# A fused mixer, state-space and feed-forward kernel: units 1, 4 and 5 in another order, two chunks' feed-forward moved into the last unit, three comparisons moved to ScalarE

### What is the reference?

```python
def reference(x, txt, ...):
    h = _L0_tok_ref(x, ...)                    # scores * d_gamma, times v, projection, PReLU
    h = jnp.concatenate([h, txt], axis=1)      # 1024 image tokens and 512 text tokens
    h = h + _L0_attn_ref(_layernorm(h), ...)   # a forward and a backward state-space mixer
    h = h + _L0_ffn_ref(_layernorm(h), ...)
    return h

def mamba_mixer(x, ...):
    xh, z = jnp.split(x @ in_proj.T, 2, axis=-1)
    xc = _silu(conv(xh) + conv_b)              # 4 taps
    dt, Bm, Cm = jnp.split(xc @ x_proj.T, ...)
    delta = softplus(dt @ dt_w.T + dt_b)
    dA, dBu = exp(delta * A), delta * Bm * xc  # 16 states a channel
    h_t = dA * h_(t-1) + dBu                   # the scan
    y = sum_n(h * Cm) + xc * Dp
    return (y * _silu(z)) @ out_proj.T

def _L0_ffn_ref(x, ...):
    weights = x @ wr + br
    _, idx = jax.lax.top_k(weights, k)         # the top half of the 1536 tokens, less one
    sel = x[idx[:kk]]
    y = (_gelu(sel @ w1 + b1) @ w2 + b2) * weights[idx[:kk]]
    return scatter(y) + x
```

### What does the change do?

In unit 1 the turn of chunk 1, the convolution of unit 2 and its session come earlier, and a gate's convolution, its copy and a residual come later; one SiLU of a gate moves to the next session. The copy of unit 3's output with its sums, the squares and the middle of chunk 1's norm move ahead of decays in unit 4. In units 4 and 5 ten of the zero multiplications go, and four others, into the SIDE bank, are put into unit 5. TensorE multiplies the hidden layer of two chunks in pairs 6 and 7 of the last unit; ScalarE's part of these two chunks stands right after the loop, ahead of the copy of the last output. The comparisons of token tiles 6, 7 and 8 with the later tiles move from VectorE to ScalarE as two passes of Sign each, with sums, and TensorE adds their ranks.

```diff
-HID_BANKS = [(0, 1), (2, 4), (0, 1)]
+HID_BANKS = [(4, 5), (0, 1), (4, 2)]
...
+        SIGNED = (TC + 2, TC + 3, TC + 4)
         PIECES = [*((j, j, NT) for j in (TC, TC + 1)), *((j, TC, NT) for j in range(TC)),
-                  *((j, j, NT) for j in range(TC + 2, NT)), *((j, j, TC) for j in range(TC))]
+                  *((j, j, j + 1 if j in SIGNED else NT) for j in range(TC + 2, NT)), *((j, j, TC) for j in range(TC))]
...
-        LAST_OUT = bank[5]
+        LAST_OUT, Y_OUT = bank[2], (bank[5], bank[1])
...
                 if u == 1:
                     silu_z(0)
                 silu_x(u, SIDE)
-                if u == 2:
-                    silu_z(1)
-                if u > 1:
+                if 1 < u < 4:
+                    silu_z(u - 1)
+                if u > 2:
                     silu_z(u)
...
             for u in range(1, NU):
                 for j in range(PAIRS):
-                    if (u, j) == (1, 2):
+                    if (u, j) == (1, 1):
                         session(2)
                     if (u, j) == (NU - 1, 5):
                         root3(1)
+                    if (u, j) == (NU - 2, 5):
+                        copy_out(u - 1)
+                        mean_and_squares3(0)
+                    if (u, j) == (NU - 2, 6):
+                        middle3(0)
                     if pair(u, j) + 2 < NU * PAIRS:
                         decays(pair(u, j) + 2)
                     if (u, j) == (NU - 2, 7):
                         root3(0)
                     if (u, j) == (1, 0):
                         normed(1)
+                    if (u, j) == (1, 4):
                         z_copy(2)
-                    if (u, j) == (1, 1):
                         new_resid(1)
-                    late = 1 if u == 1 else 0
                     if u + 1 < NU:
                         if j == 0 and u > 1:
                             session(u + 1)
-                        if j == 1 + late:
+                        if j == 1:
                             raw(u + 1)
...
                     if (u, j) == (NU - 1, 0):
                         turned(0)
+                    if (u, j) == (NU - 1, 1):
                         weight_row(0)
-                    if j == (5 if u < NU - 1 else 1):
                         copy_out(u - 1)
-                    if (u, j) in ((NU - 2, 6), (NU - 1, 2)):
-                        mean_and_squares3(u + 2 - NU)
-                        middle3(u + 2 - NU)
+                    if j == 5 and u < NU - 2:
+                        copy_out(u - 1)
+                    if (u, j) == (NU - 1, 2):
+                        mean_and_squares3(1)
+                        middle3(1)
...
+            def compare_signs(k):
+
+                j = SIGNED[k]
+                lo, n = signed_at(k), P * (NT - 1 - j)
+                act.wait_ge(row_copied, 2)
+                act.wait_ge(n3, n3_at(1, 14))
+                act.wait_ge(part_done, pair(NU - 2, PAIRS - 1) + 1)
+                a.activation(signs[:, lo:lo + n], w_row[:, (j + 1) * P:L], ACT.Sign, scale=-1.0,
+                             bias=stat3[:, WT, j:j + 1]).then_inc(signs_done, 1)
+                act.wait_ge(signs_done, k + 1)
+                a.activation(higher_act[:, lo:lo + n], signs[:, lo:lo + n], ACT.Sign, bias=1.0,
+                             accum_out=row_sum[:, 1, j:j + 1]).then_inc(act_compared, 1)
+
+            nc.scalar.preload_act_table_set("gelu_apprx_tanh_and_others")
+            act.wait_ge(part_done, pair(NU - 2, PAIRS - 1) + 1)
+            hidden(0)
+            hidden(1)
+            nc.scalar.preload_act_table_set("natural_log_exp_and_others")
+            ffn_out(0)
+            ffn_out(1)
+            for k in range(len(SIGNED)):
+                compare_signs(k)
             copy_out(NU - 1)
             root3(2)
             nc.scalar.preload_act_table_set("gelu_apprx_tanh_and_others")
-            hidden(0)
             weight_row(2)
             turned(2)
-            hidden(1)
-            ffn_out(0)
             hidden(2)
-            ffn_out(1)
             ffn_out(2)
...
+            def keep_side():
+                pe.wait_ge(added, NU - 1)
+                mm(SIDE[:, :], zeros[:, 0:P], zeros[:, :])
+
             def fill(u, j):

                 middle = {1: 1, 4: 1, 6: 1}
-                light = {1: middle, 2: middle, 3: middle, 4: {**middle, 7: 2},
-                         5: {0: 2, 1: 2, 2: 1, 3: 1, 5: 3, 6: 2, 7: 1}}
+                light = {1: middle, 2: middle, 3: middle, 4: {1: 1, 4: 1, 7: 1}, 5: {0: 1}}
                 return light[u].get(j, 0)
...
+            def hidden(m):
+                pe.wait_ge(ffn_in, 16)
+                pe.wait_ge(ones_row, 1)
+                pe.wait_ge(xt_copied, 2 * m + 2)
+                if m == 0:
+                    pe.wait_ge(drive_done, own(END))
+                if m == 1:
+                    pe.wait_ge(scanned, 2 * (END - 1))
+                if m == 2:
+                    pe.wait_ge(y_t_done, 1)
+                    pe.wait_ge(added, NU)
+                for hg in range(2):
+                    mm(bank[HID_BANKS[m][hg]][:, :], W["w_1"][:, hg * P:(hg + 1) * P], xl_t[:, cols(FINAL_ORDER[m])])\
+                        .then_inc(hid_mm, 1)
...
+                    if J == PAIRS:
+
+                        for i in range(2):
+                            spread_delta(J + 2, i)
+                        turn(1)
+                        sums(2)
+                        for i in range(2):
+                            spread_du(J + 3, i)
+                        conv_x(2, SIDE)
+                        for k in range(3, 6):
+                            sums(k)
+                    elif (u, j) in ((NU - 2, 6), (NU - 1, 0), (NU - 1, 4)):
...
-                if u == 1 and j == 0:
-                    turn(1)
-                    conv_z(2)
-                if u == 1 and j == 1:
-                    conv_x(2, SIDE)
...
                     if j == 1:
                         project(u - 1)
+                    if 2 <= j < 6:
+                        keep_side()
                     if j == 6:
                         weight_rows(1)
+                        hidden(0)
                     if j == 7:
                         turn3(1)
+                        hidden(1)
...
             stood(NU - 1)
             project(NU - 1)
-            hidden(0)
-            hidden(1)
+            ffn_out(0)
+            ffn_out(1)
             pe.wait_ge(pool_fills, 1)
             mm(bank[3][:, 0:NT], ones_b[:, :], zero_b[:, :], stop=False, skip_group_check=True)
             ranks(0)
             ranks(1)
+            turn_out(0)
             weight_rows(2)
             turn3(2)
-            ffn_out(0)
-            ffn_out(1)
+            for k in range(len(SIGNED)):
+                signed_ranks(k)
+            turn_out(1)
             hidden(2)
...
-                if (u, j) == (1, 1):
+                scans(J)
+                if (u, j) == (1, 0):
                     image_norm(1)
-                scans(J)
-                if j == (2 if u == 1 else 1):
+                if j == 1:
                     gate(u - 1)
```

More of the change, by code:

```diff
@@ L152, in carve @@
             return [flat[:, o:o + n] for o, n in zip(at, sizes)]
-        hid, y_t = carve(gamma[:, :, :, :].rearrange("p h s t -> p (h s t)"), 2 * L, L // 2)
+        hid, y_t, signs, higher_act = carve(gamma[:, :, :, :].rearrange("p h s t -> p (h s t)"), 2 * L, L // 2, L // 2, L // 2)
         w_row = x_pair[:, 0:L]
@@ L157, in build @@
         higher = states[:, 0:NT * L // 2].bitcast(BF16).rearrange("p (j t) -> p j t", j=NT)
+        signs, higher_act = signs.bitcast(BF16), higher_act.bitcast(BF16)
         xl, sq3 = (b[:, :, :, :].rearrange("p c t d -> p (c t) d") for b in (x_mid, x_sq))
@@ L213, in build @@
         compared, ranked = sem("compared"), sem("ranked")
+        signs_done, act_compared = sem("signs_done"), sem("compared_by_scalar")
         y_turned, final, out_ready, out_stored = sem("y_turned"), sem("final_step"), sem("out_ready"), sem("out_stored")
@@ L293, in build, with signed_at @@
         MIXING = NI - FIRST_MIXED
+        SIGNED = (TC + 2, TC + 3, TC + 4)
         PIECES = [*((j, j, NT) for j in (TC, TC + 1)), *((j, TC, NT) for j in range(TC)),
-                  *((j, j, NT) for j in range(TC + 2, NT)), *((j, j, TC) for j in range(TC))]
+                  *((j, j, j + 1 if j in SIGNED else NT) for j in range(TC + 2, NT)), *((j, j, TC) for j in range(TC))]
+        def signed_at(k):
+            return sum(P * (NT - 1 - j) for j in SIGNED[:k])
         ROW_BANK = [7, 7, 6]
@@ L387, in c_product @@
                     pool.wait_ge(ret_mm, 2 * NI)
-                    pool.wait_ge(du_done, 2)
+                if J == 5:
+                    pool.wait_ge(s1_done, 2)
                 if J in NORM_AHEAD:
@@ L431, in _ @@
                         half_c_product(u, j)
-                    if u == 0 and j == 5:
+                    if u == 0 and j == 4:
```

(73 more changed lines are left out.)

### What did one profiled run look like?

How to read it: one execution, slowest core, us unless ns; L and a number is a source line. 1 busy time by engine, 2 the same in 40 slices (tenths; PEclk the granted TensorE clock), 3 DMA queues, 4 the chain that set the end, 5 groups by cost and what they waited for, 6 DMA issues and landing times.

```text
span 251.9 us, 3357 instructions; the slowest of 8 cores (249.2 to 251.9 us)
## 1 busy us (share of the span) xinstructions
PE 224.6 (89%) x991; PEld 85.7 (34%) x991; DVE 214.6 (85%) x290; ACT 146.1 (58%) x301; POOL 155.0 (62%) x85
## 2 busy tenths in 40 slices
PE   7998898897697969999999999999978898988890
PEld 2632342223122223333433334433422342334450
DVE  2739889989788558999999999999969869879994
ACT  2395235895484796479545975398573267043740
POOL 3110342553938829999998999989965863570101
PEclk9999999999689999999999999999999998699997
DMA  6579643001444000444044413442141000000002
GB/s 140 184 200 315 177 69 46 6 0 13 48 56 48 4 3 9 49 56 48 10 47 56 49 17 34 49 56 31 21 49 13 3 0 0 0 3 3 0 3 62
DMA packets 7449, 12.45 MB, mean 49 GB/s; under 512 B 1956, under 2 KB 2212, under 8 KB 7432
## 3 DMA queue, kind: packets, MB, share of 16 engines
q1 hardware_dynamic: 6992, 11.24, 26.8%
q10 hardware_dynamic: 440, 1.00, 1.2%
HBM read 6.07 MB, written 0.39 MB: 26 GB/s over the span
## 4 chain that ended last, share of the span: by engine, by line
PE 51%; DVE 11%; ACT 7%; issue 4%; DVEq 0%
PE psum L780 51%; DVE states L1450 3%; ACT psum L603 2%; DVE states L1311 1%; DVE states L1445 1%; DVE states L1354 1%; ACT x_sq L481 1%; ACT resid L521 1%; DVE x_sq L1414 1%; ACT L559 1%; ACT sz L556 0%; DVE x_rms L1540 0%; ACT x_mid L481 0%; ACT front L666 0%; DVE y_gate L1363 0%
## 5 line engine op out<-in xcount | busy, mean ns | idle before, releaser
L603 ACT ACTIVATE psum<-psum,a_neg 128x512 f32<-128x512 f32 x96 | 59.6, 657 | 45.0 <-PE psum L780 44.7
L780 PE MATMUL psum<-delta,pick 32*128 32x512 f32 x192 | 65.5, 645 | 0.0
L399 POOL TENSOR_TENSOR front<-gamma,c_all 128x1024 f32<-128x1024 f32 x24 | 56.4, 2364 | 14.5 <-DVE gamma L1354 7.2
L399 POOL TENSOR_TENSOR front<-states,c_all 128x1024 f32<-128x1024 f32 x19 | 44.7, 2362 | 20.8 <-DVE du L1330 6.7
L780 PE MATMUL psum<-du,pick 32*128 32x512 f32 x148 | 50.5, 671 | 7.2 <-DVE states L1311 5.9
L1311 DVE TENSOR_TENSOR states<-psum,b_all 128x1024 f32<-128x1024 f32 x37 | 44.9, 1213 | 7.0 <-issue 5.8
L1354 DVE TENSOR_TENSOR_SCAN states<-psum,states 128x512 f32<-128x512 f32 x38 | 46.2, 1251 | 5.0 <-ACT psum L603 4.8
L780 PEld LDWEIGHTS psum<-delta,pick 32*128 32x128 f32 x192 | 20.3, 185 | 36.0 <-issue 32.0
L1354 DVE TENSOR_TENSOR_SCAN gamma<-psum,gamma,states 128x512 f32<-128x512 f32 x24 | 29.2, 1267 | 0.3 <-ACT psum L603 0.2
L414 POOL TENSOR_TENSOR u_drive<-u_drive,b_all 128x1024 f32<-128x1024 f32 x11 | 25.9, 2355 | 0.0
L399 POOL TENSOR_TENSOR gamma<-states,c_all 128x1024 f32<-128x1024 f32 x4 | 9.4, 2362 | 26.6 <-DVE states L1354 19.1
(11 more groups left out here) (158 smaller groups left out, 301.5 us busy)
## 6 DMA issues: line engine op xcount, KB each, us to landing
u_drive<-du SPq DMA_DIRECT2D x22, 256.0 KB
gamma<-in_gamma_t SPq DMA_DIRECT2D x8, 512.0 KB, 9.9
ssm_weights<-in_pack_ssm ACTq DMA_DIRECT2D x1, 708.0 KB, 9.3
front<-in_first SPq DMA_DIRECT2D x1, 504.0 KB, 5.5
ffn_weights<-in_pack_ffn SPq DMA_DIRECT2D x1, 360.0 KB, 12.6
out<-x_rms SPq DMA_DIRECT2D x1, 256.0 KB, 2.7
mix_weights<-in_pack_mix ACTq DMA_DIRECT2D x1, 128.5 KB, 8.4
resid<-in_txt ACTq DMA_DIRECT2D x1, 128.0 KB, 6.0
```

What stands on the lines that cost most here:

```text
L399: g_.tensor_tensor(y_part(J), states_of(d, 2 * j, 2), c_all[:, u % 2, :].rearrange("p (o t) -> p o t", o=1).to_broadcast([P, 2, CH]), ALU. ...
L603: a.activation(o[:, :], o[:, :], ACT.Exp, scale=a_neg[:, n:n + 1]).then_inc(decay_done, 1)
L780: return t_.matmul(o, lhsT, rhs, start=start, stop=stop, **kw)
```

### How long did it take before?

| | before |
|---|---|
| time, median of 3 runs (lowest to highest) | 254.15 us (254.03 to 256.43) |
| the profiled execution's own time | 253.7 us |
| its span, slowest core (core 2) | 251.9 us |
| spans of all cores | 249.2 to 251.9 us |
| busy: TensorE, VectorE | 224.6 us (89%), 214.6 us (85%) |
| busy: GpSimd, ScalarE | 155.0 us (62%), 146.1 us (58%) |
| mean granted TensorE clock, slowest core | 0.968 |
| VectorE busy in 134 to 166 us (mid kernel) | 31.41 us of 32 |
| VectorE busy in 82 to 92 us (unit 1) | 4.33 us of 10 |
| granted clock, 208 to 218 us (unit 5) | 0.68 |

### What did the forecast say?

The prediction took ScalarE to limit unit 1, TensorE unit 5, and VectorE's comparisons the end after the last scan. Its sum was 254.15 - 3.5 - 5 + 1 + 5 - 2 = 249.65 us; predicted 249.6, range 245.5 to 254.5.

### Did it help?

The edit cost 2.1% of the run time.

The change made the kernel slower: 259.43 us (median; 259.15 to 259.48) against 254.61 us for the kernel before in the same comparison, a ratio of 1.0208 with a 95% interval of 1.017 to 1.0245. The profiled execution took 259.48 us; its slowest core spans 257.7 us, core 2 (the slowest before) 256.6 us.

The account below looks back on a forecast made before the run.

Parts of the forecast that it names:

- Unit 1, 3.5 us credited: Unit 1: scans into gamma waited 6.0 us for decays; moving work earlier or later on ScalarE credited 3.5 us.
- Units 4 and 5, 4 us net: Units 4 and 5: 5 us credited for fewer fills and shorter waits, less 1 us for ScalarE's summing ahead of decays.
- the wait of 2.62 us behind three fills: Before the last scans: three fills taking 4.03 us stand ahead of the last spread, and the scans wait 2.62 us.
- the forecast's strongest danger: Unit 5: TensorE at lower clock without fills, no scan gain, late root costs 5 us or more; 256 us; slower over 1%: 0.18.
- The tail, 3 us of loss: After the last scan: 5 us lost to the late root, 2 us saved on VectorE's comparisons.
- 5 us for the late root: Tail: ScalarE does loads, hidden activations, output copies and sign passes before root3; VectorE's norm waits, put at 5 us.
- 2 us of comparisons saved: Tail: VectorE is spared three comparisons, the widest 0.87 us, together 2 us.
- 7.5 us of gain: Units 1, 4 and 5: credits of 3.5 and 5 us, less 1 us for ScalarE's summing work.

Follow-up runs that it names:

- both remedies: Changed kernel with ScalarE's last output copy and root ahead of the sign passes, and five multiplications of zeros in TensorE's idle after the last scan: 254.31 us.

### Why was the prediction wrong?

The forecast was 249.6 us and faster; the kernel took 259.43 us, 2.1% slower than before.

The main cause. After its last scan VectorE has to wait for one small result of ScalarE, the root of the last chunk's norm, and the change put other work ahead of it on ScalarE, a stretch of 14.4 us from 220.72 to 235.14 us: two table loads, four hidden activations, two output copies and six sign passes. VectorE stood idle 6.32 us for the root, TensorE 6.68 us behind VectorE, and TensorE then ran the last chunk's feed-forward at half clock. On the core that was slowest before, the stretch behind the last scan grew from 23.8 to 33.9 us. With that stretch as before and only the new order of the units left, the kernel took 250.20 us, so the moved feed-forward and comparisons cost 9.2 us.

Point by point:

- **Unit 1, 3.5 us credited for decays that reach the scans sooner: right in size.** The first scan of unit 2 starts 4.2 us earlier on the core that was slowest before (100.6 us instead of 104.8) and 3.4 us earlier in the median of the eight cores. The way there is not quite the forecast's. The waits of scans for decays shrank from 10.8 us to 2.0 over the whole kernel, but a gate in unit 1 now waits 4.25 us for TensorE, where it had no wait before. And 2.0 of the 4.2 us were gained before unit 1's first scan (66.5 us instead of 68.5), which no run isolates. The forecast also put nearly all of the old waiting down to ScalarE's own work; of the 5.8 us in unit 1, ScalarE itself waited 1.3 us for TensorE.
- **Units 4 and 5, 4 us net: a credit that was not there.** The forecast took the wait of 2.62 us behind three fills (multiplications of zeros) for the price of the fills. That wait stood on two of the eight cores only, those whose granted clock was 0.66 and 0.68 from 208 to 218 us; on the other six, with the same fills at a granted clock of 1.00, the scans had no such wait. (With the fills put back into the changed kernel it was the same: 2.6 to 2.9 us on six cores at 0.69 from 205 to 216 us, none on the two at 1.00.) Units 2 to 5, from the first scan of unit 2 to the end of the last scan, took 117.0 to 117.1 us on those six before (119.7 on the two) and 117.2 to 118.5 us on all cores after: 1.2 us gained on the core that was slowest before, nothing on the six. The wait of 2.62 us did go, but without the fills TensorE ran at a granted clock of 0.50 from 190 to 200 us, a gate waited 1.96 us for it, and later VectorE stood idle 2.43 us more ahead of a product, for which the profile names no releaser. So the forecast's strongest danger, the low clock in unit 5 with no gain for the scans, did come. It isn't what made the kernel slower than before: with the ten fills back and the four new ones out it took 258.98 us, and with only the tail as before, at the same 0.50, it took 250.20 us.
- **The tail, 3 us of loss: this is the step that failed; it lost 10.1 us.** The forecast set 5 us for the late root against 2 us of comparisons saved, and added them as if VectorE were the only engine there. The comparisons did save 2.0 us (13.1 us from the norm's restart to the last comparison before, 11.1 after). The rest was mis-sized in three terms, on the core that was slowest before: the wait for the root was 6.3 us and not 5; the norm began 2.5 us later after the last scan (6.9 us instead of 4.4), mostly because TensorE multiplied the hidden layer of the second chunk, 1.96 us, ahead of the last states, so that the gate waited 1.90 us; and at the end VectorE waited 3.3 us for TensorE. 2.5 + 6.3 - 2.0 + 3.3 = 10.1. On six of the eight cores the norm began 5.5 us after the last scan before, so that the loss against them is 9.0 us. Against the run with the tail as before it is 9.2 us.
- **The term that was missing: a second chain.** From the root the last chunk also goes by its weights, its turn, the hidden layer and the output to the end. At half clock these two layers took 3.75 and 3.78 us instead of 1.9 each. Seven multiplications of zeros in TensorE's idle took the time from 259.43 to 256.55 us without shortening the wait for the root; moving the root ahead of the sign passes took it to 256.07 us and left the half clock; both together, with five such multiplications, took it to 254.31 us. With the multiplications alone the late root stays; with the root alone VectorE still waits 3.2 to 5.2 us for TensorE at the end.
- **The sign passes.** They take ScalarE 4.2 us (230.40 to 234.61 us) to save VectorE 2.0 us. With the comparisons back on VectorE and all else as changed the kernel took 255.72 us, and the wait for the root was 2.23 us.

Ahead of the tail the forecast had 7.5 us of gain, and the new order of the units alone brought 4.4. So the error of 9.8 us lies for some 3 us in the units and for some 6 us in the tail, which lost 9.2 us and not 3.

What is left with both remedies against 250.20 us, some 4 us, was not isolated by a run. Its trace shows 2.52 us of waiting at the gate, 2.23 us for the root and 1.63 us at the end, against 2.0 us fewer comparisons; together 4.4.

The trace bears on two things that the Trainium skill states. Its page "TensorE: Matmul & The Clock Gate", section "What's actually happening", says that a monitor of TensorE's activity gates its clock down to half when it idles; the trace agrees, with a granted clock of 1.00 before the 6.68 us of idle and 0.59 in the stretch with it, and 3.75 against 1.96 us for the same multiplications. Its page "ScalarE: Activation LUTs", section "What ACT_TABLE_LOAD costs", gives 1.28 us for a load and another 1.38 us of drain; the trace agrees with the first only: the load at 220.72 took 1.28 us and the activation behind it started at 222.02, 1.30 us after the load had started.

### What carries over to other kernels?

Before work is moved to an engine that looks idle, find what the engine must still deliver to the others in that stretch, and put that ahead of the moved work: here 58% of ScalarE's time was busy before, but a tiny root on it set when the busiest engine could go on. Count the idle that a late result brings to every engine that waits for it, directly or through another, and for TensorE also the slower multiplications after the idle. And when a change has two parts in different stretches, a run of each part tells more than the sum: one part here was worth 4.4 us and the other cost 9.2.

### What did the runs show of the hardware that was not expected?

A product of 128x512 on VectorE and one on GpSimd that start at the same moment don't run side by side at full speed. In the run with the root ahead of the sign passes, on its slowest core, VectorE's took 1.82 us and GpSimd's 1.27:

```profile
219.72 1.82 DVE L1529 TENSOR_TENSOR front<-states,c_all 128x512 f32<-128x512 f32 x1
219.72 1.27 POOL L419 TENSOR_TENSOR front<-states,c_all 128x512 f32<-128x512 f32 x1
```

In the changed kernel's own trace, core 2, it was the other way round, 0.69 us for VectorE's and 1.80 us for GpSimd's:

```profile
219.12 0.69 DVE L1529 TENSOR_TENSOR front<-states,c_all 128x512 f32<-128x512 f32 x1
219.12 1.80 POOL L419 TENSOR_TENSOR front<-states,c_all 128x512 f32<-128x512 f32 x1
```

This is not new with the change. Before, the two started together on six of the eight cores, and VectorE's took 1.8 us; on cores 0 and 2 GpSimd's started 1.13 us ahead, and VectorE's took 0.69 us. That is the 1.1 us by which the stretch behind the last scan was longer on the six (24.9 us against 23.8). At 0.69 us each, VectorE alone would need some 1.4 us for both products (an estimate), so splitting the last product over the two engines brings little when they start together; no run here isolates why.

After the same idle TensorE's clock does not come back at the same time on every core. With the comparisons back on VectorE, cores 0 and 2 both idled 2.58 us, and the eight small multiplications behind it took 2.08 and 2.07 us, where they took 1.16 before the change. The hidden layer that followed took 3.75 us on core 0 and 1.95 on core 2.
